# Scores of two heads in the two row halves of TensorE's array, probabilities scaled in place, P times V in two sections

### Which function is being tuned?

```python
# 16 batches: x 112 x 256, ctx 375 x 256; 8 heads of 64
latents = layer_norm(layernorm(x)); ctx = layer_norm(ctx)
q = l2norm(latents @ Wq) * q_scale
k, v = split(concat([ctx, latents]) @ Wkv)      # 487 keys
k = l2norm(k) * k_scale
attn = softmax(where(mask, 8 * q @ k.T, -max))   # per head, 112 x 487
x = x + tanh(g_xattn) * layer_norm((attn @ v) @ Wo)
# then a gated mixture of 8 experts over the 1792 tokens:
S = sigmoid(layernorm(x) @ Wg).T; G, I = top_k(S, 448)
x = x + tanh(g_ffn) * scatter_add((gelu(xt[I] @ W1 + b1) @ W2 + b2) * G)
```

### What does the change do?

The high and low parts of keys and queries lie in separate copies over all 128 partitions, each written by one instruction where there were two; the second copy of the queries is gone. A pair of heads is scored by six matmuls of 64 rows, alternating between the two row halves, into two banks. VectorE writes its result into `prob` (four buffers), ScalarE takes the exponential in place, VectorE inverts the sums of each pair, and ScalarE multiplies each head's probabilities by the inverse in place, before they are transposed. The 16 small matmuls, the copy of their result and the multiplication after P times V are gone. P times V is issued in two sections of four heads. The order of the pieces on all engines is another, and the two banks for transposes are shared out anew. The orders of ScalarE, VectorE and GpSimd are left out below.

```diff
         kT = sb("kT", [P, 2, 2, KI, KP], F32R)
         qT = sb("qT", [P, 2, 2, KI, S], F32R)
-        qT_low = sb("qT_low", [P, 2, 2, KI, S], F32R)
         V = sb("V", [P, 2, KT, INNER])
         nm = sb("nm", [S, 2, KP])
-        negs = sb("negs", [S, 2, KP])
         least = sb("least", [S, H])
-        prob = sb("prob", [S, 2, KP])
+        prob = sb("prob", [S, 4, KP])
         den = sb("den", [S, 2, H])
         rden = sb("rden", [S, H])
-        pT = sb("pT", [P, 4, KT, S])
-        rden_rows = sb("rden_rows", [P, KI, S])
-        on = sb("on", [P, KI, S])
+        pT = sb("pT", [P, H, KT, S])
         oT = sb("oT", [P, 2, KI, S], F32R)
...
             def empty_k(slot, t):
                 b, par, _ = slot.at(1)
                 wait_for(act, t_full[t_bank_of(f"kT{t}")], t_number(slot, f"kT{t}"))
-                for side, rows in enumerate(SIDES):
-                    last = nc.scalar.activation(kT[rows, par, side, :, t * KR:(t + 1) * KR],
-                                                pieces(KI, KR)(bankT[t_bank_of(f"kT{t}")])[rows], ACT.Copy)
-                last.then_inc(t_high, 1)
+                nc.scalar.activation(kT[:, par, 0, :, t * KR:(t + 1) * KR],
+                                     pieces(KI, KR)(bankT[t_bank_of(f"kT{t}")]), ACT.Copy).then_inc(t_high, 1)
 
             def empty_q(slot):
                 b, par, _ = slot.at(1)
                 wait_for(act, qk_done, 1)
                 wait_for(act, t_full[t_bank_of("qT")], t_number(slot, "qT"))
-                for side, rows in enumerate(SIDES):
-                    last = nc.scalar.activation(qT[rows, par, side, :, :], pieces(KI, S)(bankT[t_bank_of("qT")])[rows],
-                                                ACT.Copy, scale=qk_scale[rows, 0:1])
-                last.then_inc(t_high, 1)
-
-            def repeat_q(slot):
-
-                b, par, _ = slot.at(1)
-                wait_for(act, t_high, high_number(slot, "qT"))
-                for side, rows in enumerate(SIDES):
-                    last = nc.scalar.activation(qT[SIDES[1 - side], par, side, :, :],
-                                                qT[rows, par, side, :, :].bitcast(F32), ACT.Copy)
-                last.then_inc(q_twice, 1)
+                nc.scalar.activation(qT[:, par, 0, :, :], pieces(KI, S)(bankT[t_bank_of("qT")]),
+                                     ACT.Copy, scale=qk_scale[:, 0:1]).then_inc(t_high, 1)
 
             def exp(slot, h):
                 b, par, _ = slot.at(0)
                 wait_for(act, neg_done, H * b + h + 1)
-
-                wait_for(act, p_full, H * b + h - 1)
                 if h == 0:
 
-                    wait_for(act, rden_done, b - 1)
-                nc.scalar.activation(prob[:, h % 2, :], negs[:, h % 2, :], ACT.Exp, bias=least[:, h:h + 1],
+                    wait_for(act, rden_done, H // 2 * (b - 1))
+                nc.scalar.activation(prob[:, h % 4, :], prob[:, h % 4, :], ACT.Exp, bias=least[:, h:h + 1],
                                      scale=-1.0, accum_out=den[:, par, h:h + 1]).then_inc(exp_done, 1)
 
+            def scale_p(slot, k, h):
+
+                b, _, _ = slot.at(k)
+                wait_for(act, rden_done, H // 2 * b + h // 2 + 1)
+                nc.scalar.activation(prob[:, h % 4, :], prob[:, h % 4, :], ACT.Copy, scale=rden[:, h:h + 1]).then_inc(scaled, 1)
+
             def empty_p(n, h):
 
                 wait_for(act, p_full, n)
-                wait_for(act, pv_done, n - 4)
-                nc.scalar.activation(pT[0:KR, h % 4, :, :],
+                wait_for(act, pv_done, n - H)
+                nc.scalar.activation(pT[0:KR, h, :, :],
                                      bankP[0:KR, 0:KT * S].rearrange("p (t s) -> p t s", t=KT),
                                      ACT.Copy).then_inc(p_free, 1)
 
-            def empty_rden(slot):
+            def high_o(slot):
 
                 b, _, _ = slot.at(-1)
-                wait_for(act, on_done, b)
-                empty_t(slot, "oT", rden_rows[:, :, :], pieces(KI, S))
-
-            def high_o(slot):
-
-                b, _, _ = slot.at(-1)
-                wait_for(act, on_done, b + 1)
+                wait_for(act, pv_done, H * (b + 1))
                 wait_for(act, wo_full, b)
-                nc.scalar.activation(oT[:, 0, :, :], on[:, :, :], ACT.Copy).then_inc(o_high, 1)
+                nc.scalar.activation(oT[:, 0, :, :], pieces(KI, S)(bankO), ACT.Copy).then_inc(o_high, 1)
...
                 wait_for(dve, s_full, H * b + h + 1)
 
-                wait_for(dve, exp_done, H * b + h - 1)
+                wait_for(dve, p_full, H * b + h - 3)
                 settle(dve)
-                nc.vector.tensor_tensor_reduce(negs[:, h % 2, :], bankS[0:S, h % 2, 0:KP], nm[:, par, :], 1.0, MIN_START,
+                nc.vector.tensor_tensor_reduce(prob[:, h % 4, :], bankS[0:S, h % 2, 0:KP], nm[:, par, :], 1.0, MIN_START,
                                                ALU.add, ALU.min, least[:, h:h + 1]).then_inc(neg_done, 1)
 
-            def divide(slot):
-                b, par, _ = slot.at(-1)
-                wait_for(dve, exp_done, H * (b + 1))
-                wait_for(dve, on_done, b)
-                nc.vector.reciprocal(rden[:, :], den[:, par, :]).then_inc(rden_done, 1)
-
-            def normalise(slot):
-                b, _, _ = slot.at(-1)
-                bank = t_bank_of("oT")
-                wait_for(dve, pv_done, H * (b + 1))
-                wait_for(dve, t_free[bank], t_number(slot, "oT"))
-                wait_for(dve, o_low, b)
-                nc.vector.tensor_tensor(on[:, :, :], pieces(KI, S)(bankO), rden_rows[:, :, :], ALU.mult).then_inc(on_done, 1)
+            def divide(slot, k, pair):
+
+                b, par, _ = slot.at(k)
+                wait_for(dve, exp_done, H * b + 2 * pair + 2)
+                wait_for(dve, scaled, H * (b - 1) + 2 * pair + 2)
+                nc.vector.reciprocal(rden[:, 2 * pair:2 * pair + 2], den[:, par, 2 * pair:2 * pair + 2]).then_inc(rden_done, 1)
...
                 wait_for(dve, t_high, high_number(slot, f"kT{t}"))
-                for side, rows in enumerate(SIDES):
-                    last = nc.vector.tensor_tensor(kT[SIDES[1 - side], par, side, :, cols], pieces(KI, KR)(bankT[bank])[rows],
-                                                   kT[rows, par, side, :, cols].bitcast(F32), ALU.subtract)
-                last.then_inc(t_free[bank], 1)
+                nc.vector.tensor_tensor(kT[:, par, 1, :, cols], pieces(KI, KR)(bankT[bank]),
+                                        kT[:, par, 0, :, cols].bitcast(F32), ALU.subtract).then_inc(t_free[bank], 1)
 
             def low_q(slot):
                 b, par, _ = slot.at(1)
                 bank = t_bank_of("qT")
                 wait_for(dve, t_high, high_number(slot, "qT"))
-                for side, rows in enumerate(SIDES):
-                    last = nc.vector.scalar_tensor_tensor(
-                        out=qT_low[rows, par, side, :, :], in0=pieces(KI, S)(bankT[bank])[rows], scalar=qk_scale[rows, 0:1],
-                        in1=qT[rows, par, side, :, :].bitcast(F32), op0=ALU.mult, op1=ALU.subtract)
-                last.then_inc(t_free[bank], 1)
+                nc.vector.scalar_tensor_tensor(
+                    out=qT[:, par, 1, :, :], in0=pieces(KI, S)(bankT[bank]), scalar=qk_scale[:, 0:1],
+                    in1=qT[:, par, 0, :, :].bitcast(F32), op0=ALU.mult, op1=ALU.subtract).then_inc(t_free[bank], 1)
...
-            def scores(slot, h):
+            def scores(slot, pair):
+
                 b, par, _ = slot.at(0)
-                if h == 0:
+                if pair == 0:
 
 
                     for bank in range(2):
                         wait_for(pe, t_free[bank], t_before(slot, bank) - (1 if slot.steady or slot.s + 1 < B else 0))
-                    wait_for(pe, q_twice, b + 1)
-
-                wait_for(pe, neg_done, H * b + h - 1)
-                side = h % 2
-
-                nc.tensor.matmul(bankS[0:S, h % 2, 0:KP], qT[:, par, side, h // 2, :], kT[:, par, side, h // 2, :],
-                                 start=True, stop=False)
-                nc.tensor.matmul(bankS[0:S, h % 2, 0:KP], qT_low[:, par, side, h // 2, :], kT[:, par, side, h // 2, :],
-                                 start=False, stop=True).then_inc(s_full, 1)
+
+                wait_for(pe, neg_done, H * b + 2 * pair)
+                for n, (a, k) in enumerate(((0, 0), (1, 0), (0, 1))):
+                    for side, rows in enumerate(SIDES):
+                        last = nc.tensor.matmul(bankS[0:S, side, 0:KP], qT[rows, par, a, pair, :], kT[rows, par, k, pair, :],
+                                                start=(n == 0), stop=(n == 2), tile_position=(side * DH, 0))
+                last.then_inc(s_full, 2)
 
             def transpose_p(n, h):
-                wait_for(pe, exp_done, n)
+                wait_for(pe, scaled, n)
                 wait_for(pe, p_free, n - 1)
                 for t in range(KT):
```

(306 more changed lines are left out.)

23 lines of the change are left out of this document (2 added, 21 removed).

### What did one profiled run look like?

The page is one execution under the profiler, slowest core; times in us unless marked ns, Lnnn a source line. Parts: engine busy times, 40 slices in busy tenths (PEclk is TensorE's granted clock), DMA queues, the critical chain, the costliest instruction groups (busy, mean ns, idle before and its releaser), DMA issues.

```text
span 766.5 us, 16665 instructions
## 1 busy us (share of the span) xinstructions
PE 680.5 (89%) x5079; PEld 583.8 (76%) x5079; DVE 639.3 (83%) x1625; ACT 497.2 (65%) x1003; POOL 346.0 (45%) x382
## 2 busy tenths in 40 slices
PE   0689999999999999999999999951199999999993
PEld 0467888888888888888888888741089999999992
DVE  7679999989999999999999997747759888888761
ACT  1468889888898888898898898941014433334420
POOL 1325355546546546556446545311022565444533
PEclk9979999999999999999999999995569999999997
DMA  7301022101101101101100000005001565544422
GB/s 200 98 0 34 28 83 73 46 14 32 44 12 32 44 12 32 44 12 32 39 12 11 18 2 18 19 14 170 0 26 50 134 159 147 147 120 115 104 25 24
DMA packets 29591, 42.61 MB, mean 56 GB/s; under 512 B 3456, under 2 KB 23744, under 8 KB 29440
## 3 DMA queue, kind: packets, MB, share of 16 engines
q1 hardware_dynamic: 23920, 34.78, 14.8%
q0 software_dynamic: 5632, 7.34, 5.9%
HBM read 34.78 MB, written 7.34 MB: 55 GB/s over the span
## 4 chain that ended last, share of the span: by engine, by line
PE 82%; DVE 7%; issue 3%; SPq 2%; ACT 2%; DMA 1%; POOL 1%; DVEq 0%; POOLq 0%; ACTq 0%
PE bankK L407 20%; PE bankV L407 19%; PE bankS L407 10%; PE bankO L1552 7%; PE bankP L1537 7%; PE bankS L1528 4%; PE bankS L1530 3%; PE bankT L1504 3%; DVE hit L1263 2%; PE bankT L1563 2%; PE bankT L1462 1%; DMA b_rows<-in_L_ffn_b_dram 1%; PE bankO L1700 1%; PE bankT L1513 1%; PE bankT L1594 1%
## 5 line engine op out<-in xcount | busy, mean ns | idle before, releaser
L517 POOL TENSOR_TENSOR rnorm<-ss_max,minus_half 122x8 f32<-122x8 f32 (+1 forms) x80 | 135.8, 1697 | 6.7
L407 PE MATMUL bankK<-even 128*122 128x512 f32 x384 | 103.6, 406 | 8.2 <-DVE even L1094 5.8
L407 PE MATMUL bankV<-even 128*122 128x512 f32 x384 | 106.5, 413 | 0.1
L734 ACT ACTIVATE prob<-negs,least 112x488 f32<-112x488 f32 x128 | 89.7, 703 | 25.4 <-DVE least L1026 24.9
L892 ACT ACTIVATE hid<-bankS,b1T 128x448 f32<-128x448 f32 x64 | 40.7, 635 | 97.7 <-PE bankS L407 97.7
L1026 DVE CUSTOM_DVE_ANT_0 negs<-bankS,nm 112x488 f32<-112x488 f32 x128 | 84.1, 658 | 14.3 <-PE bankS L1530 9.2
L407 PEld LDWEIGHTS bankK<-even 128*122 128x122 f32 x384 | 70.2, 187 | 28.8 <-DVE even L1094 6.2
L588 POOL DMA_INDIRECT ex<-tokens_scratch,idx x32 | 42.4, 1324 | 107.0 <-issue 79.0
L1106 DVE TENSOR_TENSOR kT<-bankT,kT 64x488 fp32r<-64x488 f32 x128 | 85.0, 664 | 3.9 <-ACT kT L704 0.7
L407 PEld LDWEIGHTS bankV<-even 128*122 128x122 f32 x384 | 68.8, 189 | 15.4 <-DVE y_o L1055 0.3
L741 ACT ACTIVATE pT<-bankP 122x448 f32<-122x448 f32 x128 | 69.7, 544 | 10.4 <-PE bankP L1537 9.1
(11 more groups left out here) (224 smaller groups left out, 1522.6 us busy)
## 6 DMA issues: line engine op xcount, KB each, us to landing
raw<-in_L_ffn_W_dram SPq DMA_DIRECT2D x16, 1024.0 KB, 5.7
ctx_in<-in_ctx_dram SPq DMA_DIRECT2D x16, 375.0 KB
x_in<-in_x_dram SPq DMA_DIRECT2D x16, 112.0 KB
x_res<-in_x_dram SPq DMA_DIRECT2D x16, 112.0 KB, 2.2
out_dram<-x SPq DMA_DIRECT2D x16, 112.0 KB, 1.9
tokens_scratch<-x SPq DMA_DIRECT2D x16, 112.0 KB, 1.9
raw<-in_L_xattn_Wkv_dram SPq DMA_DIRECT2D x1, 1024.0 KB, 10.7
b_all<-in_L_ffn_b_dram SPq DMA_DIRECT2D x1, 896.0 KB, 5.2
```

What stands on the lines that cost most here:

```text
L407: mm = nc.tensor.matmul(out, lhs(a), rhs(b), start=first and n == 0, stop=last and n == 2)
L517: nc.gpsimd.tensor_tensor(rnorm[0:rows, m, :], ss_max[0:rows, m, :], minus_half[0:rows, 0:H], ALU.pow).then_inc(rn_done, 1)
L734: nc.scalar.activation(prob[:, h % 2, :], negs[:, h % 2, :], ACT.Exp, bias=least[:, h:h + 1], scale=-1.0, accum_out=den[:, par, h:h + 1]). ...
```

### What were the times without the change?

| | |
|---|---|
| time, median of 3 runs | 767.14 us (766.91 to 768.47) |
| the profiled execution's own time | 768.66 us |
| its span in the profile | 766.5 us |
| busy, share of the span: PE, DVE, ACT, POOL | 89%, 83%, 65%, 45% |
| granted TensorE clock, mean | 0.954 |

### What was expected?

The prediction took TensorE to bound the loop: 0.77 us from spreading and 0.5 us from scores, together 1.3 us a slot over about 15 slots, 20 us off, nothing for stalls or last slots, gave 747 us, range 734 to 766.

### Did it help?

New time over old: 0.9875, so faster.

The changed kernel takes 758.1 us (757.93 to 758.49, 4 runs) against 767.81 us for the kernel before on the same chip: a ratio of 0.9875, 95% interval 0.9854 to 0.9896, 9.7 us less. Forecast were 747 us, 734 to 766. The direction was right and the result lies in the range, but of the forecast 20 us only 9.7 came.

What follows compares the result with a forecast made beforehand.

Steps and rivals of the forecast that it cites:

- TensorE bounds the loop: In the loop: TensorE, busy for all of 100 us, sets the slot of about 29 us; each microsecond saved comes off it.
- nothing starves it there: In the loop: ScalarE gains 4.8 us of scalings a slot, loses about as much, stays above 90% busy; no stalls likeliest.
- the spreading gives 0.77 us a slot: In each slot: the 16 small matmuls that spread the inverse sums go, saving 0.77 us.
- the row halves run side by side: In the scores: a pair's six matmuls overlap as three steps of 0.22 us, 0.66; if not, 1.32.
- scoring in row halves would save 0.5 us a slot: In the scores: a pair falls from 0.88 to about 0.75 us, saving 0.5 us a slot.
- some loss at each switch: In a pair's scores: switching row halves costs something, so about 0.75 us a pair instead of 0.66.
- the last slots change nothing: In the last slots, which wait on latency: the spreading step goes and the scaling comes, for no net change.
- the forecast's 15: Over the kernel: about 15 slots save 1.3 us each, 20 us in all.
- The slower outcome: In the scores: halves not overlapping cost 1.0 us a slot net, some 15 us, 782 us; chance of slower 0.14.

### Why the prediction missed the size

The main cause of the measured 9.7 us is work taken off TensorE, which bounds the loop, and the largest single piece of it is the spreading of the inverse sums over the rows by small matmuls. In the kernel before it took 0.77 us of the chain in every slot (one batch's share of the loop). With twice that work put back, the changed kernel took 780.03 us instead of 758.1, and the loop's slot grew by 1.53 us, twice 0.77.

- That TensorE bounds the loop, so that its work comes off the slot one to one: right. It is busy for all of 300 to 400 us before and after, and the slot fell from 29.20 to 28.25 us. That nothing starves it there although ScalarE gets eight scalings: right too; ScalarE was busy for 88.7% of that stretch before and 89.5% after, where just above 90% was forecast.
- That the spreading gives 0.77 us a slot: right, as above.
- That the row halves run side by side: right. Six matmuls of 488 columns took 0.85 us, where one full-width matmul of those columns takes 0.22. The Trainium skill, TensorE: Matmul & The Clock Gate, Part 3, says that tiles at different positions run concurrently; the trace agrees.
- That scoring in row halves would save 0.5 us a slot, at about 0.75 us a pair: this step failed, and with its sign. The pair took 0.85 us, 0.19 above three steps of 0.22 and nearly the 0.88 of four full-width matmuls, and each time the full-width piece behind it grew by 0.14 to 0.18 us (keys 1.58 for 1.40, transposes of keys 0.57 for 0.42, of queries 0.53 for 0.38). With four full-width matmuls a pair in the same place and nothing else changed, the kernel took 750.24 us: the row halves cost 7.9 us where 7.5 (15 slots of 0.5) were to be saved. The prediction allowed for "some loss at each switch" inside the pair, but not for a loss at both ends of each stretch. The Trainium skill, TensorEngine Tiling (Array Packing), Key Properties, says that changing the tiling mode, not just the tile, drains the engine; the trace agrees with a loss at each change, here 0.19 us in the pair and 0.14 to 0.18 us behind it.
- Left out: that P times V is issued in two sections instead of four. Each section pays the same at its ends: in the kernel before, the transposes behind one took 0.53 us for 0.39. Four sections of 0.92 us became two of 1.68, 0.3 us a slot less, and two stretches fewer pay behind them, about 0.3 more by the same rows. That regrouping was not run by itself, so its 0.6 us is argued from these rows, not shown. It roughly offsets what the row halves cost, 0.46 us a slot by the run at full width: -0.77 - 0.6 + 0.46 is -0.91 us a slot, and -0.95 was measured. By this estimate 15 slots would have given some 9 us less without the regrouping, so that the kernel became faster at all owes much, by luck, to a term that the forecast did not have.
- That the last slots change nothing: wrong. From the first transpose of normalised rows in the loop's last slot to the end the changed kernel takes 5.9 us more. TensorE idles for about half of 475 to 480 us, mostly waiting for ScalarE (7.5 us in 465 to 505 us, for scalings and for copies of the transposed probabilities), and then the granted clock is near its half level (1.2 GHz for 2.4): the last section of P times V takes 3.25 us instead of 1.69. With small extra matmuls at TensorE's waits, which held the clock at 1.00 up to 500 us, this part was 3.0 us shorter in the trace and the kernel took 755.27 us (753.78 to 756.93), though the intervals of the two ratios overlap. With the scaling of the last slots on VectorE the time did not change (757.78 us), but the clock fell sooner there. That the rest is the longer chain of each pair, with the scaling in it, is argued, not shown.
- Ahead of the same transpose in the loop's first slot 5.9 us were won. Of these 1.8 lie in the last two slots before it (57.75 to 55.94 us), which score already and were counted in the forecast's 15. The other 4.0 us were not named; 1.3 of them are loads that landed sooner on the chain (24.85 us for 26.13). No run took the remainder apart, and it stays open.
- The slower outcome was named as 782 us, if the halves do not overlap; they overlap.

### What carries over to other kernels?

Price a packed matmul by its stretch, not by its steps: here each stretch of packed matmuls between full-width ones cost 0.15 to 0.19 us at its start (a section of P times V took 1.68 us alone and 1.53 behind other packed work; a pair's scores 0.85 for 0.66) and 0.14 to 0.18 us on the piece behind it, so scores in three packed steps lost against four at full width. Gather packed work into few stretches, and lay it next to packed work of the same kind. When a change lengthens the chain in the last slots, where nothing else fills TensorE's waits, count the lower clock for the pieces that follow (here 3.25 us for 1.69).

### What had not been expected of the hardware

- The order of issue of two row halves was of no account: alternating or three of one half and then three of the other, the six took 0.85 us, and the kernels 758.1 and 757.26 us (the latter a single run).
- A plain fp32 matmul of 128 columns by 128 rows from SBUF, not a transpose, stands as two instructions in the trace; six of them took 1.35 to 1.54 us.
- A key copy on ScalarE over 128 partitions took 596 ns, over 64 partitions 571: halving the instructions halved the time.
